# Attention of a two-layer block: keys on partitions, and the row maxima from a pass of their own

**Profiler page.** One profiled execution on the slowest core, in us unless ns is written; L12 is line 12 of the kernel. 1 busy time (PEld: TensorE's weight loads), 2 busy tenths in 40 slices (PEclk: granted clock), 3 DMA queues, 4 the chain that ended last, 5 costly groups with the idle time before them and its releaser, 6 DMA issues. The chain is left out here.

```text
span 3021.7 us, 49011 instructions
## 1 busy us (share of the span) xinstructions
PE 2942.0 (97%) x16896; PEld 2203.2 (73%) x16896; DVE 1886.3 (62%) x2891; ACT 1288.3 (43%) x2251; POOL 270.3 (9%) x517
## 2 busy tenths in 40 slices
PE   6999999999999999999999999999997999999999
PEld 5766866776677667767766776677666888888887
DVE  5677377647755774677377647755776555655555
ACT  2554255335524551554155335524553233333323
POOL 0011011101110110011011101110110000000000
PEclk9999999999999999999999999999998999999999
DMA  5542554274336435642554274336434322222332
GB/s 188 172 98 78 189 144 94 80 218 109 76 106 209 98 70 164 172 97 78 185 146 95 78 218 110 77 106 210 99 69 143 94 72 77 75 78 73 94 94 69
DMA packets 268256, 355.26 MB, mean 118 GB/s; under 512 B 157728, under 2 KB 158496, under 8 KB 268064
## 3 DMA queue, kind: packets, MB, share of 16 engines
q1 hardware_dynamic: 251680, 319.24, 36.6%
q0 software_dynamic: 16384, 33.59, 4.9%
HBM read 195.44 MB, written 117.44 MB: 104 GB/s over the span
## 5 line engine op out<-in xcount | busy, mean ns | idle before, releaser
L434 DVE TENSOR_REDUCE neg_max<-ps 128x1 f32<-128x1024 f32 x512 | 624.1, 1219 | 68.6 <-PE ps L581 68.6
L280 ACT ACTIVATE pr<-ps,neg_max 128x1024 f32<-128x1024 f32 x512 | 569.3, 1112 | 22.2 <-DVE neg_max L434 22.2
L292 ACT ACTIVATE pt<-ps 128x512 f32<-128x512 f32 x512 | 306.5, 599 | 626.6 <-PE ps L588 626.6
L588 PEld LDWEIGHTS ps<-ident,pr 128*128 128x128 f32 x4096 | 445.8, 141 | 156.4 <-issue 95.4
L588 PE MATMUL ps<-ident,pr 128*128 128x128 f32 x4096 | 552.1, 278 | 7.9 <-ACT pr L280 7.9
L601 PE MATMUL ps<-pt,v_sb 128*64 128x256 f32 x4096 | 549.7, 391 | 0.0
L473 DVE COPY pt<-ps 128x512 f32<-128x512 f32 x512 | 352.9, 689 | 280.8 <-PE ps L588 280.8
L581 PE MATMUL ps<-k_hh,q_st 128*128 128x512 f32 x1024 | 446.3, 436 | 0.0
L601 PEld LDWEIGHTS ps<-pt,v_sb 128*64 128x64 f32 x4096 | 250.4, 136 | 254.0 <-issue 176.4
L581 PE MATMUL ps<-k_ll,q_st 128*128 128x512 f32 x1024 | 401.7, 392 | 0.0
L260 POOL DMA_DIRECT2D ho_hi<-o_stage x256 | 132.7, 518 | 1986.2 <-DVE o_stage L455 1840.0
(11 more groups left out here) (110 smaller groups left out, 3805.2 us busy)
## 6 DMA issues: line engine op xcount, KB each, us to landing
k_hh<-k_hi_scratch SPq DMA_DIRECT2D x128, 256.0 KB, 4.9
k_ll<-k_lo_scratch SPq DMA_DIRECT2D x128, 256.0 KB, 5.8
xb<-x SPq DMA_DIRECT2D x36, 512.0 KB, 8.4
x_res<-x_scratch SPq DMA_DIRECT2D x66, 256.0 KB, 3.2
v_scratch<-v_stage SPq DMA_DIRECT2D x64, 256.0 KB, 2.8
q_hi_scratch<-qk_stage_hi SPq DMA_DIRECT2D x64, 256.0 KB, 2.1
q_lo_scratch<-qk_stage_lo SPq DMA_DIRECT2D x64, 256.0 KB, 2.4
v_sb<-v_scratch SPq DMA_DIRECT2D x64, 256.0 KB, 2.9
```

Source lines behind the costliest of these rows:

```text
L280: nc.scalar.activation(pr[:, t % 2, :], ps[:, S_BANK + 2 * (t % 2):S_BANK + 2 * (t % 2) + 2, :].rearrange("p a n -> p (a n)"), ACT.Exp, bi ...
L292: nc.scalar.activation(pt[:, (i // UNIT) % 2, 0:4, (i % UNIT) * P:(i % UNIT + 1) * P], ps[:, T_BANK, :].rearrange("p (k q) -> p k q", k=4) ...
L434: nc.vector.tensor_reduce(neg_max[:, t % 4:t % 4 + 1], ps[:, S_BANK + 2 * (t % 2):S_BANK + 2 * (t % 2) + 2, :].rearrange("p a n -> p (a n) ...
L588: last = nc.tensor.transpose(ps[:, T_BANK + j, k * P:(k + 1) * P], pr[:, t % 2, (4 * j + k) * P:(4 * j + k + 1) * P], ident[:])
```

**Starting point.**

| | before |
|---|---|
| time, median of 3 runs | 3027.48 us (3026.49 to 3028.33) |
| span of the profiled execution | 3021.7 us |
| TensorE, matmul | busy 2942.0 us, 97% |
| TensorE, weight load | busy 2203.2 us, 73% |
| VectorE | busy 1886.3 us, 62% |
| ScalarE | busy 1288.3 us, 43% |
| GpSimd | busy 270.3 us, 9% |
| granted TensorE clock, 80 to 3021 us | 0.99 to 1.00 |
| first value-projection matmul of layer 0, first image | starts at 25.3 us |
| last value-projection matmul of layer 0, eighth image | starts at 2031.9 us |
| GpSimd's one addition, 128x2048 elements | 4.53 us |

**Task.**

```python
# layer 0; x is (8, 512, 32, 32), so N = 1024 columns an image, 8 heads of 64 channels
h = group_norm(x, gn_scale, gn_bias)                  # 32 groups
qkv = einsum('oc,bcn->bon', qkv_w, h) + qkv_b
q, k, v = split into heads                            # each (B, 8, 64, N)
attn = softmax(einsum('bhcn,bhcm->bhnm', q * 64**-0.5, k), axis=-1)
out = einsum('bhnm,bhcm->bhcn', attn, v)
x = x + einsum('oc,bcn->bon', proj_w, out) + proj_b
# layer 1, which the change leaves alone: one-head attention over all of x read as (2, 512, 64, 64)
```

**Patch.** Scores are made twice for each head. A first pass, with queries on partitions, makes one product (hi queries, stacked on themselves, against keys hi over lo) of which only the row maxima are kept. They are negated, transposed by VectorE and spread by four DMAs into one row of the lo-query tile, beside which the key tile has a row of ones. A second pass, with keys on partitions, makes the scores less the maximum directly, and ScalarE's exponential writes them in the layout that the values need, with no transposes. One pass of a head runs beside the other pass of the next head. GpSimd adds the eight exponential tiles of a head, two products with a matrix of ones make the sums, and all values products of a head stand in one stretch behind its eight steps. SyncE's queue also moves the outputs. The output projection and the start of the image's attention are reordered to fit. Layer 1 is unchanged.

```diff
+        q_hh = sb("q_hh", [P, 2, N], F32R)
+        k_st = sb("k_st", [P, 2, N], F32R)
+        q_lx = sb("q_lx", [P, 2, N], F32R)
+        k_hx = sb("k_hx", [P, 2, N], F32R)
         v_sb = sb("v_sb", [P, 2, KT, HD])
-        pt = sb("pt", [P, 2, KT, UNIT * P])
-        pr = sb("pr", [P, 2, N])
+        pt = sb("pt", [P, KT, N])
+        acc = sb("acc", [P, 2, N])
...
+                def load_head(head, loads):
+                    e, rows = head % 2, slice(head * HD, (head + 1) * HD)
                     lo, hi = slice(0, HD), slice(HD, P)
-                    dst, src = ((q_st[lo, e, :], q_dram[0]), (q_st[hi, e, :], q_dram[1]),
-                                (k_hh[lo, e, :], k_dram[0]), (k_hh[hi, e, :], k_dram[0]),
-                                (k_ll[lo, e, :], k_dram[1]), (k_ll[hi, e, :], k_dram[1]))[n]
-                    sp.dma_start(dst.bitcast(F32), src[rows, :]).then_inc(qk_loaded[e], 16)
-                def load_v(head, e):
-                    sp.dma_start(v_sb[:, e, :, :], v_dram[head].rearrange("(t p) d -> p t d", p=P)).then_inc(v_loaded[e], 16)
+                    for n in loads:
+                        dst, src = ((q_hh[lo, e, :], q_dram[0]), (q_hh[hi, e, :], q_dram[0]),
+                                    (k_st[lo, e, :], k_dram[0]), (k_st[hi, e, :], k_dram[1]),
+                                    (q_lx[lo, e, :], q_dram[1]), (k_hx[lo, e, :], k_dram[0]))[n]
+                        sp.dma_start(dst.bitcast(F32), src[rows, :]).then_inc(qk_loaded[e], 16)
+                def load_v(head):
+                    sp.dma_start(v_sb[:, head % 2, :, :], v_dram[head].rearrange("(t p) d -> p t d", p=P)
+                                 ).then_inc(v_loaded[head % 2], 16)
+                def spread_shift(b, head):
+                    sp.wait_ge(shift_ready, b * HEADS + head + 1)
+                    row = q_lx[HD:HD + 1, head % 2, :].bitcast(F32).rearrange("p (t q i) -> p t q i", q=4, i=32)
+                    for quad in range(4):
+                        sp.dma_start(row[:, :, quad, :], shift_t[quad * 32:quad * 32 + QT, :]).then_inc(shift_in[head % 2], 16)
+                def move_out(b, head):
+                    sp.wait_ge(o_done, b * HEADS + head + 1)
+                    pair, e = head // 2, head % 2
+                    for part in range(2):
+                        for c in range(2):
+                            dst = ho[part][e * HD:(e + 1) * HD, pair, c * BANK:(c + 1) * BANK]
+                            sp.dma_start(dst.bitcast(F32), o_stage[c * HD:(c + 1) * HD, part, :].bitcast(F32)).then_inc(o_moved, 16)
...
+                    for h in range(HEADS):
+                        if h < HEADS - 1:
+                            spread_shift(b, h + 1)
+                        if h < HEADS - 2:
+                            sp.wait_ge(st_ready, b * HEADS * KT + (h + 1) * KT)
+                            load_head(h + 2, range(6))
+                        if h >= 1:
+                            move_out(b, h - 1)
+                        if h < HEADS - 2:
+                            sp.wait_ge(pv_ready, b * HEADS + h + 1)
+                            load_v(h + 2)
...
+                        sums = acc[:, h % 2, :]
+                        for j in range(1, KT):
+                            if j == 1 and h >= 2:
+                                pool.wait_ge(sum_ready, b * HEADS + h - 1)
+                            pool.wait_ge(exp_done, b * HEADS * KT + h * KT + j + 1)
+                            if j > 1:
+                                pool.wait_ge(acc_done, b * HEADS * ADDS + h * ADDS + j - 1)
+                            nc.gpsimd.tensor_tensor(sums, pt[:, 0, :] if j == 1 else sums, pt[:, j, :], ALU.add).then_inc(acc_done, 1)
...
+                def exp(b, h, t):
+                    if h == 0:
...
+                    else:
+                        if t == 0:
+                            act.wait_ge(pv_ready, b * HEADS + h)
+                        act.wait_ge(acc_done, b * HEADS * ADDS + (h - 1) * ADDS + max(t, 1))
+                    act.wait_ge(st_ready, b * HEADS * KT + h * KT + t + 1)
+                    bank = ST_BANK + 2 * (t % 2)
+                    nc.scalar.activation(pt[:, t, :], ps[:, bank:bank + 2, :].rearrange("p a n -> p (a n)"), ACT.Exp
+                                         ).then_inc(exp_done, 1)
...
+                def row_max(b, h, t):
+                    for half in range(HALVES):
+                        dve.wait_ge(s_ready, b * HEADS * 2 * QT + (h * QT + t) * 2 + half + 1)
+                        nc.vector.tensor_reduce(half_max[:, t, half:half + 1], ps[:, half, :], AX_X, ALU.max, negate=True
+                                                ).then_inc(max_done, 1)
+                def shifts(b, h):
+                    dve.wait_ge(max_done, b * HEADS * 2 * QT + (h + 1) * 2 * QT)
+                    nc.vector.tensor_tensor(shift[:, 0:QT], half_max[:, :, 0], half_max[:, :, 1], ALU.min).then_inc(shift_done, 1)
+                    dve.wait_ge(shift_done, b * HEADS + h + 1)
+                    nc.vector.transpose(shift_t[:], shift[:].bitcast(F32)).then_inc(shift_ready, 1)
+                def output(b, h):
+                    dve.wait_ge(sum_ready, b * HEADS + h + 1)
+                    nc.vector.reciprocal(r_bc[:], ps[:, sum_bank(h), :]).then_inc(inv_done, 1)
+                    dve.wait_ge(inv_done, b * HEADS + h + 1)
+                    o = ps[:, O_BANK + h % 2, :]
+                    nc.vector.tensor_tensor(o, o, r_bc[:], ALU.mult).then_inc(o_scaled, 1)
+                    dve.wait_ge(o_hi_done, b * HEADS + h + 1)
+                    nc.vector.tensor_tensor(o_stage[:, 1, :], o, o_stage[:, 0, :].bitcast(F32), ALU.subtract).then_inc(o_done, 1)
...
+                def scores(b, h, t):
+                    e = h % 2
+                    if t == 0:
+                        pe.wait_ge(qk_loaded[e], b * 4 * 96 + (h // 2 + 1) * 96)
+                        if h >= 3:
+                            pe.wait_ge(inv_done, b * HEADS + h - 2)
                     for half in range(HALVES):
-                        for n, k_parts in enumerate((k_hh, k_ll)):
-                            last = nc.tensor.matmul(ps[:, S_BANK + 2 * (t % 2) + half, :], q_st[:, e, t * P:(t + 1) * P],
-                                                    k_parts[:, e, half * BANK:(half + 1) * BANK], start=(n == 0), stop=(n == 1))
-                    last.then_inc(s_ready, 1)
-                def transposes(t):
-                    for j in range(2):
-                        for k in range(4):
-                            last = nc.tensor.transpose(ps[:, T_BANK + j, k * P:(k + 1) * P],
-                                                       pr[:, t % 2, (4 * j + k) * P:(4 * j + k + 1) * P], ident[:])
-                        last.then_inc(t_ready, 1)
-                def sums_across(par):
-                    for j in range(2):
-                        last = nc.tensor.transpose(ps[:, O_BANK + par, UQ + j * P:UQ + (j + 1) * P], r_rep[:, j, :], ident[:])
+                        if not (h == 0 and t == 0):
+                            pe.wait_ge(max_done, b * HEADS * 2 * QT + (h * QT + t) * 2 + half - 1)
+                        nc.tensor.matmul(ps[:, half, :], q_hh[:, e, t * P:(t + 1) * P], k_st[:, e, half * BANK:(half + 1) * BANK],
+                                         start=True, stop=True).then_inc(s_ready, 1)
+                def scores_turned(b, h, t):
+                    e = h % 2
+                    if t == 0:
+                        pe.wait_ge(shift_in[e], b * 4 * 64 + (h // 2 + 1) * 64)
+                    if h == 0 and t < 2:
+                        pe.wait_ge(qk_lo_done, b * QK_ITEMS + (14, 16)[t])
+                    else:
+                        pe.wait_ge(exp_done, b * HEADS * KT + h * KT + t - 1)
+                    for half in range(HALVES):
+                        cols = slice(half * BANK, (half + 1) * BANK)
+                        out = ps[:, ST_BANK + 2 * (t % 2) + half, :]
+                        nc.tensor.matmul(out, k_st[:, e, t * P:(t + 1) * P], q_hh[:, e, cols], start=True, stop=False)
+                        last = nc.tensor.matmul(out, k_hx[0:HD + 1, e, t * P:(t + 1) * P], q_lx[0:HD + 1, e, cols],
+                                                start=False, stop=True)
+                    last.then_inc(st_ready, 1)
+                def sums_across(b, h):
+                    pe.wait_ge(acc_done, b * HEADS * ADDS + (h + 1) * ADDS)
+                    for c in range(2):
+                        last = nc.tensor.matmul(ps[c * HD:(c + 1) * HD, sum_bank(h), :], ones[:],
+                                                acc[:, h % 2, c * BANK:(c + 1) * BANK], start=True, stop=True)
+                    last.then_inc(sum_ready, 1)
+                def values(b, h):
+                    e = h % 2
+                    pe.wait_ge(v_loaded[e], b * 4 * 16 + (h // 2 + 1) * 16)
+                    if h >= 2:
```

(153 more changed lines are left out.)

192 lines of the change are left out of this document (40 added, 152 removed).

**Predicted.** The tile reload at each head's end was expected to bind layer 0: six heads at 26 us, one at 22, one at 18, 196 us an image against 190, +48 us over 8 images; 3070 us, range 2940 to 3150.

**After the run.** New time over old: 1.1333, so slower.

| | before | after |
|---|---|---|
| time, median | 3026.98 us (3024.7 to 3028.33) | 3431.89 us (3421.76 to 3439.2) |
| ratio to before, 95% interval | | 1.1333 (1.1312 to 1.1354) |
| span of the profiled execution | 3021.7 us | 3431.3 us |
| mean granted TensorE clock | 0.996 | 0.906 |

The change makes the kernel 13% slower, by 405 us.

What follows compares the result with a forecast made beforehand.

Steps and rivals of the forecast that it cites:

- this wait would bind: Layer 0, end of a head: the next head waits for reloaded tiles, loads 10 us, values and sums (9 us) hiding only part.
- all that lies outside the heads: Layer 0, time of an image outside its steps: taken over from the kernel before at 93 us an image.
- the heads with a reload: Layer 0, six heads of each image: 26 us each, 156 us an image.
- the last head of an image: Layer 0, eighth head, with no first pass beside it: 18 us.
- TensorE's own work in a head: Layer 0: steps 13 us, values 8 and sums 1, so 22 us a head where it needed 23.8.
- 13 + 3 + 10 = 26 us: Layer 0, head with reload: eight steps 13 us, last maximum, transposition and four small DMAs 3, six loads until landed 10.
- do not bind: Layer 0, GpSimd: seven additions a head, at half of 4.53 us each, fit into 16 to 17 us.

**Why the prediction failed, and what the time is made of.**

**The main cause.** The changed kernel is slower because the tiles of queries and keys for the head after next are reloaded only when a head's second pass is finished, and its successor needs them at once. With these reloads left out the kernel took 3018.6 us in place of 3431.9, no more than the kernel before (ratio 0.9974). Before, the same six loads had seven steps of about 3 us to land. That this wait would bind was forecast, and so the direction was right; the size was not: +43 us were forecast (3070), +405 were measured. Three terms of the forecast's sum were too small: all that lies outside the heads (by 163 us over the eight images), the heads with a reload (142 us) and the last head of an image (67 us). None had a price for TensorE's clock.

**TensorE's own work in a head: right, slightly high.** The forecast put 13 us for eight steps of six products and two half maxima each, 8 us for the values and 1 for the sums, 22 us a head. Without the reload heads two to six of an image took 20.3 to 20.5 us (12.0 for the steps, 7.0 for the values, 0.8 until these start, with the sums, and 0.5 to the next head), against 23.8 us for eight steps before. The step time alternates between 1.4 and 1.65 us, as the first-pass products, with one bank for each half, wait for the maximum. The work that was taken away is real: with the reload out and the clock held up, the kernel ran at 0.979 of before.

**The largest miss: all else was kept at 93 us an image and is 113.** The forecast took over what lies outside the heads from the kernel before. Two waits at an image's start are new: 5.3 us until the first early first-pass product (its head's loads) and 3.2 us until the first second-pass product (the spread maxima). The first head's maxima now stand ahead of its steps, with 16 products (3.8 us at 0.235). Query, key and value products take 70.3 us in the mean where they took 65.7, part of them at the lower clock. These are 17 of the 20 us; the other 3 are not traced. This term does not hang on the reload: without it all else took 113.5 us, and the eight heads 170 in place of 190, so the rest of the change lost what the heads won.

**The failed step of the reload: a head with one takes 13 + 3 + 10 = 26 us.** It took 28.96 us, 142 us over 48 heads. In the means of these heads, 13.2 us pass from the first second-pass product to the last, 5.2 from there to the first load, 9.6 until the last load has landed, and 1.0 until the next head's second pass starts. The loads were thus sized well. The way from the last second-pass product to the first load was put at 3 us and took 5.2: the joining of the maxima took 1.6 us, where it took 0.17 with GpSimd's additions made narrow, and the four small DMAs held the queue for 2.9 us. With the loads issued ahead of the small DMAs, nothing else changed, they started 0.4 us behind the last product and the kernel took 3166.9 us, 265 us less. The sum also had no term for the first-pass products that open the next head (1.0 us). That the steps came out near 13 us is luck: with the clock held up the same stretch took 11.5 us, so a term that was too large hid the clock.

**The missing term: TensorE's clock.** Idle for 6.6 us, TensorE is granted 0.5 (1.2 GHz) instead of 1.0, and works its next 6 us or so at that level, with products 0.43 us apart, not 0.235. The trace has 411 us of matmul time in that state, 406 of them in layer 0. With products that nobody reads filling the idle time, and every wait still in place, the kernel took 3302.7 us: 129 us of the loss are clock, or 0.38 us for each us of slow matmul time that this run lifted. The first step behind a reload took 2.55 us in the mean; at the upper level the steps take 1.53 us in the mean and wait for maxima in part, so not all of the slow time comes back. The page "TensorE: Matmul & The Clock Gate" of the Trainium skill, section "HAM oscillation — how this bites in real kernels", describes this pattern: a wait for DMA in each round lets the gate fall, so that each following tile starts cold; the trace agrees, with 0.63 in the idle stretch and 0.51 in the work behind it. The same section prices such time at half of the throttled duration, which makes an estimate of 206 us for 411; the measured 0.38 us for each us lifted is lower, and the measurement decides.

**The last head of an image was forecast at 18 us and took 26.4**, 67 us over the images. TensorE waited 9.4 us for the reciprocal ahead of the output projection. The timeline of VectorE there, with TensorE's product behind it:

```profile
1311.61 0.16 DVE L429 TENSOR_TENSOR gs<-gs 128x2 f32<-128x2 f32 x1 [0.19 <-DVE gs L426]
...
1311.81 2.24 DVE L431 TENSOR_TENSOR gs<-gs 128x2 f32<-128x2 f32 x1
...
1314.08 0.16 DVE L433 SCALAR_TENSOR_TENSOR gs<-gs 128x2 f32<-128x2 f32 x1
...
1314.28 2.24 DVE L429 TENSOR_TENSOR gs<-gs 128x2 f32<-128x2 f32 x1
...
1331.33 3.34 DVE L467 RECIPROCAL r_bc<-ps 128x512 f32<-128x512 f32 x1
...
1334.80 0.79 PE L623 MATMUL ps<-ho_hi,wproj_hi 128*128 128x512 f32 x1 [9.46 <-DVE r_bc L467]
```

The reciprocal of the sums (3.3 us for 128x512) stands behind the group normalization of the next image, in whose chain of 0.16 us links every second one here takes 2.24 us, about the length of a GpSimd addition (2.37). With six of seven additions cut to 8 columns the links took 0.16 us again, the wait was gone, and with the reload's earlier start the kernel took 3269.6 us, 162 us less. So the forecast that GpSimd's additions "do not bind" was right of GpSimd's own time (17 us a head) and missed what they do to VectorE.

**The terms do not simply add up.** Reload out: 413 us. Clock held: 129 us. Additions narrow: 162 us. They overlap, since an earlier reload means less idle time and less slow work. Without the reload a head took 8.4 us less; of these 7.2 us are wait (7.65 to 0.5) and 1.2 us are steps that run slow less often (13.6 to 12.4 us in the mean).

**What to carry to other kernels.**

When work is regrouped so that all users of a double-buffered tile finish at the end of a round, ask from the trace how long before its next use the buffer comes free; the reload may have lost its cover though bytes and buffers are the same, and what stands ahead of it on the same queue is part of its length. Price anew what a regrouped round does at its start and its end: here that was 20 us an image, as much as the heads won. Give every new idle stretch of TensorE a second price, the work after it at the lower clock; here it was 129 us on top of the waits. An engine that is well under its budget can still cost time through a neighbour: look at the mean of the small operations, not only at the busy share.

**What the runs showed of the hardware.**

VectorE operations with two inputs from SBUF waited for GpSimd's additions beside them: 128x8 took 1407 ns in the mean (167 with the narrow additions), links of 128x2 up to 2320 ns (160 at least), while maxima from PSUM kept their length (686 ns beside the wide additions, 685 beside the narrow). The page "SBUF — State Buffer" of the Trainium skill, section "SBUF: two separate sides", says that the two engines share a pair of ports by an exclusive lock held for the whole instruction, and that VectorE takes part with two SBUF inputs or in a two-port mode; the lengths here agree. The normalization's 128x1024 subtract-multiply, one input, went from 808 to 1327 ns and back to 808 with the narrow additions. One of its copies, 128x32, went from 181 to 2029 ns in the mean and took 2508 ns in the mean with the narrow additions (4.5 us the first time, beside the 128x2048 addition at the start of the program, 2.25 to 2.26 us the other eight times). This looks like an exception and is the clearest case: those eight times it falls on the one addition of the head that stayed wide (timeline of that kernel, GpSimd and then VectorE):

```profile
1246.92 2.41 POOL L284 TENSOR_TENSOR acc<-pt 128x1024 f32<-128x1024 f32 x1 [9.67 <-ACT pt L317]
```

```profile
1247.11 2.26 DVE L438 COPY stt<-gs 128x32 f32<-128x32 f32 x1
1249.29 0.17 DVE L439 COPY stt<-gs 128x32 f32<-128x32 f32 x1
```

The copy ends at 1249.37, the addition at 1249.33; the next copy takes 0.17 us again.

The reciprocal of 128x512 took 3325 ns, where a multiplication of that size took 700; in the kernel before it was only met at 128x4, 168 ns.
